# Rounding the experts' activations to fp16 on VectorE instead of GpSimd

**Profile.** One profiled execution on the slowest core, in us unless ns is written; L12 is line 12 of the kernel. 1 busy time (PEld: TensorE's weight loads), 2 busy tenths in 40 slices (PEclk: granted clock), 3 DMA queues, 4 the chain that ended last, 5 costly groups with the idle time before them and its releaser, 6 DMA issues.

```text
span 185.6 us, 5550 instructions; the slowest of 8 cores (181.8 to 185.6 us)
## 1 busy us (share of the span) xinstructions
PE 163.8 (88%) x2248; PEld 110.8 (60%) x2248; DVE 145.3 (78%) x370; ACT 115.0 (62%) x247; POOL 108.0 (58%) x92
## 2 busy tenths in 40 slices
PE   7269899879999999989999787898799969989993
PEld 4136367334545454535454476798668749979992
DVE  2436765989999999999985847969977677488993
ACT  3015344666888786778788689667457053867850
POOL 2401102999999999969999917546121103586650
PEclk9999999999999999999999999999999996999999
DMA  4921349974998331430000000000000000000000
GB/s 84 278 100 36 79 102 244 269 292 135 227 299 309 113 125 74 170 113 4 2 4 4 0 5 0 4 0 4 2 4 2 0 0 4 0 4 0 4 14 19
DMA packets 4985, 14.51 MB, mean 78 GB/s; under 512 B 1024, under 2 KB 2352, under 8 KB 4928
## 3 DMA queue, kind: packets, MB, share of 16 engines
q1 hardware_dynamic: 4816, 13.52, 24.6%
q0 software_dynamic: 144, 0.64, 1.5%
HBM read 12.40 MB, written 0.13 MB: 68 GB/s over the span
## 4 chain that ended last, share of the span: by engine, by line
PE 57%; DVE 12%; DMA 9%; SPq 8%; ACT 5%; issue 5%; POOL 2%; DVEq 0%; POOLq 0%; ACTq 0%
PE pO L740 12%; PE pA L786 8%; PE pB L726 7%; PE pB L768 7%; PE pA L695 7%; SPq L396 6%; DMA qst<-sc 5%; PE pO L829 4%; DMA ctxT<-in_ctxT 3%; PE pA L810 2%; DVE probs L1012 2%; ACT staging L578 2%; SPq L402 2%; PE pA L817 2%; ACT probs L569 1%
## 5 line engine op out<-in xcount | busy, mean ns | idle before, releaser
L956 DVE TENSOR_REDUCE mxp<-pA 128x1 f32<-128x512 f32 x96 | 60.1, 683 | 6.6 <-PE pA L695 5.3
L569 ACT ACTIVATE probs<-pB 128x1024 f32<-128x1024 f32 (+1 forms) x56 | 53.5, 963 | 15.8 <-PE pB L726 15.3
L578 ACT ACTIVATE staging<-pB,rest 128x128 f32<-128x128 f32 x132 | 36.8, 380 | 15.9 <-PE pB L768 15.8
L501 POOL TENSOR_SCALAR probs<-staging 128x512 f16<-128x512 f32 x33 | 25.2, 767 | 24.0 <-ACT staging L578 21.9
L740 PE MATMUL pO<-probs,vst 128*9 128x128 f32 (+1 forms) x832 | 33.2, 274 | 1.4 <-ACT probs L569 1.2
L786 PE MATMUL pA<-w2hi,probs 128*128 128x128 f16 (+1 forms) x264 | 26.7, 218 | 2.5 <-DVE probs L1012 2.3
L1012 DVE SCALAR_TENSOR_TENSOR probs<-staging,probs 128x512 f16<-128x512 f32 x33 | 25.6, 778 | 3.4 <-POOL probs L501 3.0
L695 PE MATMUL pA<-kst,qst 64*128 64x512 f16 x96 | 24.4, 381 | 2.7 <-DVE mxp L956 2.1
L740 PEld LDWEIGHTS pO<-probs,vst 128*9 128x9 f32 (+1 forms) x832 | 17.1, 89 | 14.0 <-issue 6.3
L768 PE MATMUL pB<-y16hi,w1hi 128*128 128x128 f16 x132 | 23.7, 219 | 0.9 <-ACT staging L578 0.9
L786 PEld LDWEIGHTS pA<-w2hi,probs 128*128 128x128 f16 x264 | 21.1, 98 | 4.7 <-issue 3.0
(11 more groups left out here) (164 smaller groups left out, 262.4 us busy)
## 6 DMA issues: line engine op xcount, KB each, us to landing
staging<-in_w_split SPq DMA_DIRECT2D x9, 768.0 KB, 8.8
sc<-in_side SPq DMA_DIRECT2D x2, 800.5 KB, 7.9
ctxT<-in_ctxT SPq DMA_DIRECT2D x3, 256.0 KB, 6.7
kst<-khi SPq DMA_DIRECT2D x6, 100.1 KB, 8.2
staging<-in_w_split SPq DMA_DIRECT2D x1, 528.0 KB, 11.5
staging<-in_w_split SPq DMA_DIRECT2D x1, 516.0 KB, 3.4
staging<-in_w_split SPq DMA_DIRECT2D x1, 512.0 KB, 3.6
rest<-in_rest POOLq DMA_DIRECT2D x1, 429.5 KB, 6.5
```

What stands on the lines that cost most here:

```text
L501: pool.tensor_scalar(hid16[k][0], hid[k], HID_SCALE[l], 0.0, ALU.mult, ALU.add).then_inc(hid_hi, 1)
L569: act.activation(halves[0], halves[1], ACT.Exp, scale=HD ** -0.5).then_inc(b_done, 1)
L578: last = act.activation(hid[(n - 1) % HIDS][:, cols], bank[:, cols], ACT.Silu if l == 0 else ACT.Gelu, scale=UNSCALE, bias=rb1[:, c:c + 1] ...
L956: v.reduce_max(mxp[i % 2][:, h, c:c + 1], bank[:, 0:CHUNKS[c][1]], axis=AX.X).then_inc(a_done, 1)
```

**Starting point.**

| | us |
|---|---|
| time, median of 3 runs | 186.24 (185.84 to 186.28) |
| profiled execution: own time | 187.43 |
| profiled execution: span of the slowest core, core 6 | 185.6 |
| spans of the eight cores | 181.8 to 185.6 |
| PE busy | 163.8 (88% of the span) |
| VectorE (DVE) busy | 145.3 (78%) |
| ScalarE (ACT) busy | 115.0 (62%) |
| GpSimd (POOL) busy | 108.0 (58%) |
| the roundings on GpSimd, line 501, 33 of them | 25.2, mean 0.767 |
| the remainders on VectorE, line 1012, 33 of them | 25.6, mean 0.778 |

**Task.**

```python
x = x + tanh(g_xattn[0]) * L0_xattn(layernorm(x), ctx)         # 16 heads of 8 columns
x = x + tanh(g_ffn[0])   * L0_ffn(layernorm(x))
x = x + tanh(g_xattn[1]) * L1_xattn(layernorm(x), ctx, side)   # 1 head, with a side term
x = x + tanh(g_ffn[1])   * L1_ffn(layernorm(x))

# an ffn: all 8 experts are computed, the top two of the router weigh the sum
for e in range(8):
    h = act(x @ W1[e] + b1[e]) @ W2[e] + b2[e]      # 128 -> 512 -> 128, act is silu or gelu
    out = out + w[:, e:e+1] * h
```

**Change tried.** In the step "halve" GpSimd no longer takes part. VectorE waits for the activation and for the `hid16` buffer to be free, rounds, waits for that instruction to end (`link`), and takes the remainder as before. The semaphore between the two engines is gone.

```diff
-                elif kind == "halve":                      # GpSimd's part
-                    l, e, r = a
-                    n = hid_count(*a)
-                    pool.wait_ge(c_done, PLAN.unit(("up", l, e, r, HC - 1)))
-                    if n <= HIDS:
-                        pool.wait_ge(pv_full, UNITS)
-                    else:
-                        before = [s for s in PLAN.steps if s[0] == "down" and s != ("down", 0, -1, 0)]
-                        pool.wait_ge(a_full, PLAN.unit(before[n - HIDS - 1]))
-                    k = (n - 1) % HIDS
-                    pool.tensor_scalar(hid16[k][0], hid[k], HID_SCALE[l], 0.0, ALU.mult, ALU.add).then_inc(hid_hi, 1)
...
                 elif kind == "halve":                      # VectorE's part
-                    l, k = a[0], (hid_count(*a) - 1) % HIDS
-                    dve.wait_ge(hid_hi, hid_count(*a))
+                    l, n = a[0], hid_count(*a)
+                    k = (n - 1) % HIDS
+                    dve.wait_ge(c_done, PLAN.unit(("up",) + tuple(a) + (HC - 1,)))
+                    if n <= HIDS:
+                        dve.wait_ge(pv_full, UNITS)
+                    else:
+                        before = [s for s in PLAN.steps if s[0] == "down" and s != ("down", 0, -1, 0)]
+                        dve.wait_ge(a_full, PLAN.unit(before[n - HIDS - 1]))
+                    link(v.tensor_scalar(hid16[k][0], hid[k], HID_SCALE[l], None, ALU.mult))
                     v.scalar_tensor_tensor(hid16[k][1], hid[k], HID_SCALE[l], hid16[k][0],
                                            op0=ALU.mult, op1=ALU.subtract).then_inc(hid_lo, 1)
```

More of the change, by code:

```diff
@@ L358, in flamingo @@
         router_tanh, router_halved = sem("router_tanh"), sem("router_halved")
-        hid_hi, hid_lo = sem("hid_hi"), sem("hid_lo")
+        hid_lo = sem("hid_lo")
         a_full, a_done = sem("a_full"), sem("a_done")
```

**Forecast.** VectorE was to become the bottleneck in the experts of both layers. Net losses of 4.0 us in layer 1 and 1.7 us in layer 0 sum to 5.7 us: 186.2 + 5.7 = 191.9 us, range 188.8 to 196.0 us.

**After the run.** Change in run time: +3.4%.

The changed kernel takes 192.78 us, median of 4 runs (192.49 to 193.03), against 186.23 us: slower by a ratio of 1.0342, 95% interval 1.0314 to 1.037, or 6.55 us. A time is the median of all executions of a kernel, while a ratio leaves out the few that fell in the chip's slower state, where some cores show a lower clock; so the two need not agree to the last digit.

What follows compares the result with a forecast made beforehand.

Steps and rivals of the forecast that it cites:

- VectorE becomes the bottleneck: Experts of both layers: a step needs about 1.30 us of VectorE before norm or gate work, against 1.34 us of TensorE.
- The price of one rounding: One rounding on VectorE, estimated at 0.41 us, or 0.44 us with a gap of 0.03 us.
- Layer 1, forecast net 4.0 us: Layer 1's experts: 7.0 us added by 16 roundings, less 1.7 us remainders, 0.9 us idle, about 0.4 us norm and wait.
- Layer 0, forecast net 1.7 us: Layer 0's experts: 7.5 us added by 17 roundings, less 2.0 us remainders, 2.4 us and some 1.4 us of idle time.
- The remainders were to give back: VectorE's remainders get shorter with GpSimd silent, giving back 1.7 us in layer 1 and 2.0 us in layer 0.
- idle time was to absorb: Layer 0's VectorE: 2.4 us idle before the remainders and some 1.4 us of other idle are filled by roundings.
- The way to the other side: Idle time and lag absorb VectorE's added work, GpSimd's pieces leave the chain: near 184.5 us; faster by over 0.3% given 0.05.

**Why the prediction was right.**

The prediction was 191.9 us, range 188.8 to 196.0, slower by over 0.3% with 0.91; measured 192.78 us against 186.23 us. The main cause of the outcome is that VectorE, already busy for nine tenths of the time beside the experts' matmuls, got 33 more instructions with a wait for their own end behind each, and so became the engine that sets the pace. Measured inside the kernel, layer 1's experts grew from 23.2 to 27.2 us and layer 0's, from the first activation on, from 37.2 to 39.2 us, on cores that were granted a clock of 1.00 all through these stretches.

- That VectorE becomes the bottleneck: it did. In layer 1's experts it was busy for 25.73 of 27.60 us, and TensorE, busy for 22.18 of 23.60 us before, now idles 4.5 us. With the rounding put on VectorE in layer 1 alone the kernel took 189.87 us against 186.51, in layer 0 alone 188.89 us, and each layer kept its own loss.
- The price of one rounding, estimated at 0.41 us: 0.417 us in the median, and 0.45 us to the next start where 0.44 was taken. This is in part luck. The estimate split an instruction into 0.14 us and a time per column, and took the rounding at about double the remainder's rate because a cast of 128 columns took 0.227 us. But 0.227 - 0.14 = 0.087 us on 128 columns is 0.68 ns a column, which gives 0.49 us for 512; on 33 roundings that is 2.6 us more. The measured 0.417 us fits the double rate, (0.417 - 0.14) / 512 being 0.54 ns a column, but the row did not show it.
- Layer 1, forecast net 4.0 us: measured 4.0. Layer 0, forecast net 1.7 us for its 17 roundings: measured 2.0. Terms inside these sums were mis-sized and made up for one another. The remainders were to give back 1.7 + 2.0 = 3.7 us and gave back 25.6 - 22.8 = 2.8 us (778 to 692 ns in the mean, where 785 and 800 to about 680 were taken). In layer 0 idle time was to absorb 2.4 + 1.4 = 3.8 us; by subtraction it was, with other instructions that got shorter, about 4.3 us: 17 x 0.45 = 7.6 us added, less 1.3 us from the remainders, less the 2.0 us lost.
- The way to the other side, that idle time and the steps of lag between "up" and "down" absorb the added work: they did not. With one more step of lag in layer 1 the changed kernel took 193.13 us, and layer 1 27.6 us. The kernel before with a second, unused rounding added on VectorE, and GpSimd still rounding for the matmuls, took 203.06 us.
- What the sum left out is the last 0.5 us of 6.55, outside the experts. A candidate is the part between the two additions of the second attention's output. It took 12.8 us instead of 11.6 on one core before and on five after, at a granted clock of 0.87 instead of 1.00; with layer 1 alone changed no core had it, with layer 0 alone two did. Single profiled executions can't tell whether the change makes it more frequent, and a difference of 0.5 us is no more than the 0.6 us by which the time with layer 1 alone changed (3.36 us) fell short of what its experts lost (4.0 us). This stays open.
- What the prediction took as one price, a rounding with its wait, can be parted. With the same instructions, but each rounding issued ahead of another addition, so that the remainder found it finished, the kernel took 189.64 us, and layer 1's experts 25.2 us in place of 27.2. Of these 2.0 us, 1.4 are waits behind the roundings, about a third of the 4.0 us that the layer had lost; 0.4 us is a wait behind bias additions that the kernel before had as well.

**What to carry to other kernels.**

Before moving an instruction from an engine that is off the path to one that is busy for nine tenths of the time, add up that engine's start-to-start times for one step, and compare them with the step of the engine that sets the pace: here 0.86 us for a remainder and an addition plus 0.45 us for the rounding is 1.31 us of VectorE against 1.34 us of TensorE, before any of the irregular work. Where a move is wanted all the same, put another instruction of the queue between a producer and its reader on the same engine; here that brought the kernel from 192.78 to 189.64 us with no work removed. And when VectorE and GpSimd both work on SBUF, count the time that each holds up the other.

**What the runs showed of the hardware.**

- A wait of VectorE for its own last result costs time beyond the instruction: a rounding of 128x512 fp32 numbers to fp16 held the queue for 0.45 us with its reader right behind it and for 0.34 us with an independent addition behind it. The Trainium skill, page "VectorE: DVE Perf Modes", section "The DRAIN you can't avoid", states of a chain of eight copies that a semaphore after each costs nothing extra, and also that a next instruction that is not held starts earlier. For these instructions the second is what the rows show, and the wait costs 0.11 us each; against the first, the measurement decides.
- A rounding with one SBUF input took 0.417 us where the remainder with two took 0.692 us on the same 512 columns.
- With a GpSimd rounding of 128x512 numbers added at each of the 33 steps to the changed kernel, on a core with a granted clock of 1.00 in the experts, the two layers took 6.0 us longer, about 0.18 us a step, although the two engines never pass those numbers to one another. A remainder that met such a rounding took 1.02 us in place of 0.69.
